# Semaphore waits carried by the scan's own instructions

## What was changed

The wait of VectorE on `s_mm` moves into the step's first transpose. The waits of TensorE on `s_ya` and `s_y` move into the first matmul of slice 0 and of slice `KA` = 5.

```diff
-        ve.wait_ge(s_mm, t)
         for k0, k1, sem in ((0, KA, s_ya), (KA, KC, s_y)):
-            ve.transpose(s_tp[:, 16 + 32 * k0:16 + 32 * k1], ps_sc[:, o + 32 * k0:o + 32 * k1])
+            tp = ve.transpose(s_tp[:, 16 + 32 * k0:16 + 32 * k1], ps_sc[:, o + 32 * k0:o + 32 * k1])
+            if k0 == 0:
+                tp._wait_ge(s_mm, t)
             ve.drain()
...
         for k in range(KC):
-            if k == 0:
-                te.wait_ge(s_ya, 2 * t)
-            if k == KA:
-                te.wait_ge(s_y, 2 * t)
             yk = prev + 2 * k + 1
             for j in range(4):
                 mm = te.matmul(ps_sc[32 * j:32 * j + 2, o:o + 256], uv_st[:, yk:yk + 17:16],
                                wrT[:, k * D + 256 * j:k * D + 256 * (j + 1)],
                                start=(k == 0), stop=(k == KC - 1), skip_group_check=True)
+                if k == 0 and j == 0:
+                    mm._wait_ge(s_ya, 2 * t)
+                if k == KA and j == 0:
+                    mm._wait_ge(s_y, 2 * t)
```

## The program it belongs to

```python
z = sigmoid(h @ Wg.T + bg)
def step(h, inp):                       # 2048 steps in a row, state (batch, 1024)
    x_t, z_t = inp
    pred_x = h @ Wr.T + br
    error = x_t - pred_x
    h_new = decay_factor * h + one_minus * (z_t * error)
    return (h_new, h_new)
_, ys = jax.lax.scan(step, h0, (x_t_first, z_t_first))
...
y = layernorm(y) @ Wo.T + bo;  x = x + ga * y
h = layernorm(x) * (1 + cb) + sb
x = x + gb * qat_lora_linear(gelu(qat_lora_linear(h, W_fc, ...)), W_proj, ...)
```

## Where the time went without the edit

| what | value |
|---|---|
| time before, median of 3 | 4711.02 us (4710.23 to 4723.77) |
| span of the profiled execution, slowest core | 4703.5 us |
| spans of the 8 cores | 4687.3 to 4703.5 us |
| granted TensorE clock, mean | 0.982 to 0.984 |
| busy: PE, PEld, DVE, ACT, POOL | 89%, 54%, 66%, 29%, 18% |
| chain that ended last: PE, DVE, issue, DVEq | 67%, 14%, 7%, 3% |
| of it the step's matmuls (L1015), transposes (L762), scans (L765) | 42%, 7%, 4% |

### Its profile

The page is one execution under the profiler, slowest core; times in us unless marked ns, Lnnn a source line. Parts: engine busy times, 40 slices in busy tenths (PEclk is TensorE's granted clock), DMA queues, the critical chain, the costliest instruction groups (busy, mean ns, idle before and its releaser), DMA issues.

```text
span 4703.5 us, 204941 instructions; the slowest of 8 cores (4687.3 to 4703.5 us)
## 1 busy us (share of the span) xinstructions
PE 4166.0 (89%) x79334; PEld 2548.7 (54%) x79334; DVE 3116.5 (66%) x16681; ACT 1368.3 (29%) x2306; POOL 823.1 (18%) x1264
## 2 busy tenths in 40 slices
PE   5757777799998989898999999999999999989896
PEld 1234454565555555565656565656565656555554
DVE  1358877767677767676677677767767677767760
ACT  1042046441414141414233241414141414121213
POOL 1211013221203030202121111112121212010202
PEclk9879999999999999999999999999999999999998
DMA  7323347523231314141323222232222232313135
GB/s 216 112 68 123 114 146 199 141 63 90 75 100 66 110 55 121 43 121 54 108 68 97 78 84 92 74 101 66 81 86 83 81 90 70 97 59 108 52 114 162
DMA packets 227371, 454.81 MB, mean 97 GB/s; under 512 B 55664, under 2 KB 56304, under 8 KB 223280
## 3 DMA queue, kind: packets, MB, share of 16 engines
q1 hardware_dynamic: 221312, 416.14, 29.0%
q0 software_dynamic: 5104, 25.55, 1.9%
HBM read 407.56 MB, written 33.55 MB: 94 GB/s over the span
## 4 chain that ended last, share of the span: by engine, by line
PE 67%; DVE 14%; issue 7%; DVEq 3%; ACT 1%; ACTq 1%; DMA 0%; POOL 0%; POOLq 0%; SPq 0%
PE ps_sc L1015 42%; PE ps_f L1117 10%; PE ps_p L1142 10%; DVE s_tp L762 7%; DVE uv_st L765 4%; DVEq L763 2%; PE ps_f L1041 2%; DVE h L715 2%; PE ps_f L1122 1%; PE ps_sc L1171 1%; ACTq L866 0%; DVEq L755 0%; DVEq L769 0%; DVE s_cst L758 0%; PE ps_f L1129 0%
## 5 line engine op out<-in xcount | busy, mean ns | idle before, releaser
L1015 PE MATMUL ps_sc<-wrT,uv_st 128*2 128x256 bf16 x65504 | 2190.9, 273 | 270.7 <-DVE uv_st L765 215.7
L1015 PEld LDWEIGHTS ps_sc<-wrT,uv_st 128*2 128x2 bf16 x65504 | 1418.0, 84 | 1082.3 <-issue 882.1
L762 DVE STREAM_TRANSPOSE s_tp<-ps_sc 128x160 f32<-128x160 f32 x4094 | 1262.1, 308 | 543.2 <-PE ps_sc L1015 538.7
L765 DVE TENSOR_TENSOR_SCAN uv_st<-s_tp,s_cst 128x10 bf16<-128x10 f32 x8188 | 1067.6, 172 | 320.3 <-issue 24.6
L1117 PE MATMUL ps_f<-actT,wring 128*128 128x256 bf16 x4096 | 586.2, 274 | 0.5
L1142 PE MATMUL ps_p<-wring,h 128*128 128x512 bf16 x2048 | 525.2, 381 | 1.2 <-DMA wring<-wqpr_h 1.0
L754 DVE TENSOR_TENSOR ps_sc<-uv_st,ps_sc 128x32 f32<-128x32 bf16 x2047 | 399.8, 195 | 183.9 <-issue 12.3
L954 ACT ACTIVATE h<-ps_f,bfc_fm,vecs 128x256 bf16<-128x256 f32 x512 | 288.7, 564 | 786.3 <-PE ps_f L1122 786.0
L758 DVE TENSOR_TENSOR s_cst<-ps_sc,uv_st 128x32 f32<-128x32 f32 x2047 | 393.2, 192 | 161.5 <-issue 10.8
L1117 PEld LDWEIGHTS ps_f<-actT,wring 128*128 128x128 bf16 x4096 | 364.4, 98 | 148.8 <-issue 110.8
L1171 PE MATMUL ps_sc<-wrT,wgT 128*128 128x192 bf16 x3066 | 340.1, 247 | 91.9 <-DVE s_cst L758 87.1
(11 more groups left out here) (184 smaller groups left out, 2305.7 us busy)
## 6 DMA issues: line engine op xcount, KB each, us to landing
wring<-wqfc_h SPq DMA_DIRECT2D x512, 256.0 KB, 2.7
wring<-wqpr_h SPq DMA_DIRECT2D x512, 256.0 KB, 2.7
h<-W_fc SPq DMA_DIRECT2D x64, 512.0 KB, 3.8
h<-W_proj SPq DMA_DIRECT2D x64, 512.0 KB, 3.9
wmodf<-wmod POOLq DMA_DIRECT2D x24, 1024.0 KB, 7.3
xg<-x SPq DMA_DIRECT2D x32, 512.0 KB, 5.8
x<-x SPq DMA_DIRECT2D x32, 512.0 KB, 6.9
out<-x SPq DMA_DIRECT2D x32, 512.0 KB, 2.9
```

The source lines that it names most:

```text
L762: ve.transpose(s_tp[:, 16 + 32 * k0:16 + 32 * k1], ps_sc[:, o + 32 * k0:o + 32 * k1])
L765: ve.tensor_tensor_scan(uv_st[:, cur + 16 * g + 2 * k0:cur + 16 * g + 2 * k1], s_tp[:, g + 32 * k0:g + 32 * k1 - 15:16], s_cst[:, 16 * g + ...
L1015: mm = te.matmul(ps_sc[32 * j:32 * j + 2, o:o + 256], uv_st[:, yk:yk + 17:16], wrT[:, k * D + 256 * j:k * D + 256 * (j + 1)], start=(k == ...
```

## Timing with the edit

The edit saved 4.4% of the run time.

| what | before | after |
|---|---|---|
| device time, median | 4717.4 us | 4515.6 us |
| range of the runs | 4710.23 to 4727.35 us | 4503.73 to 4623.23 us |
| ratio | | 0.956 [0.954, 0.959] |
| span of the profiled execution, slowest core | 4703.5 us | 4505.9 us |
| busy: PE, DVE | 89%, 66% | 91%, 69% |

A forecast was written before the change was run, and what follows sets the result against it. The prediction took a TensorE-VectorE dependence loop of 2047 steps as the bound; shorter hand-overs would save 0.06 us a step, 123 us in all, from 4711 us, giving 4590 us, range 4490 to 4705 us.

The forecast's parts named there:

- a loop of dependences between TensorE and VectorE: Whole scan: 2047 steps in a row, each 2.00 us of matmuls, transpose, scans and hand-overs, fill most of the span.
- two hand-overs: Matmuls to transpose 0.12 us and scans to next matmul 0.15 us, together 0.27 us a step; two removed waits stand there.
- a quarter to a third of each hand-over: Estimated saving from carried waits: 0.03 to 0.04 us per hand-over, some 0.06 to 0.07 us a step, 123 us in all.
- Other work does not take this back: Beside the widest filling, four 512-wide matmuls, a step could lose 0.14 us before TensorE itself is the limit.
- The third wait: Wait in the middle of TensorE's 32 matmuls: its semaphore has long moved when it comes; no saving counted.
- The feared way out: Carried waits hold back weight loads at two places a step: 0.02 us net, 4752 us; slower by over 0.3%: chance 0.13.

## Looking back

### Why the prediction was right in direction and range, and short in size

**What bounds the kernel.** The prediction said that a loop of dependences between TensorE and VectorE sets the time, once in each of some 2047 steps, with two hand-overs of 0.12 and 0.15 us in a step of 2.00 us, and that two of the waits stood in these. That was right. The main cause of the gain is that both hand-overs became shorter: from the end of the scans to the next matmul 0.055 us in place of 0.146, from the last matmul to the transpose 0.068 us less. The two make up 0.159 us. Of the last 1791 steps 674 are light, with little other work for TensorE between their matmuls and the next step's; these became 0.160 us shorter, 108 us in all. With three separate waits put back at their places, but on values one step old, and the deciding ones still carried, a light step stayed at 1.835 us and the kernel at 0.952 of the time before. So it isn't the number of instructions; it is whether the engine stands at a separate wait.

The trace shows where the time lies. Before, the wait instruction's record starts 0.040 us after the scans' end and lasts 0.051 us; the weight load starts 0.115 us after their end and the matmul 0.146. With the wait carried there is no such record, the weight load starts after 0.053 us and the matmul after 0.055. On VectorE the transpose started 0.067 us after the start of the wait's record, and that is the time saved.

The Trainium skill fits this: in Perfetto Trace Analysis, "Per-engine timelines", a TensorE or VectorE instruction is decoded and pushed into a wait queue, where its own semaphore releases it, while an instruction of the sequencer alone waits in the sequencer ahead of the next fetch. It follows that a carried wait hides the decoding, and the trace agrees, with 0.091 us on TensorE and 0.068 on VectorE.

**The term that was mis-sized.** The prediction estimated "a quarter to a third of each hand-over", summed it to 0.06 to 0.07 us a step, evenly over 2047 steps, and took 123 us. (A quarter to a third of 0.27 us is 0.07 to 0.09 us, which would have given 138 to 184 us.) Measured were 202 us. Where nothing else was in the way the saving was about six tenths of each hand-over (0.091 of 0.146 and 0.068 of 0.12 us), 0.160 us a step, over twice the estimate. In the 1117 heavy steps, beside the feed-forward's and the gate's products, it was only 0.04 to 0.05 us.

**"Other work does not take this back" was wrong.** The prediction left 0.14 us free on TensorE beside the widest filling, the four 512-wide matmuls 0.22 us apart that TensorE is given between two steps of the scan in the feed-forward's second product. But after the fourth the next step's first matmul starts 0.309 us later and not 0.214, and the true room was 0.05 us: the step stops at 1.946 us. With one of the four matmuls left out in nearly all steps of this product the step fell to 1.834 us and the kernel took 4447.74 us. With VectorE's wait alone carried the kernel's profiled span fell by 96 us, with TensorE's alone by 159, and with all by 198, not 255: the heavy steps reach their limit with either.

The Trainium skill, in TensorEngine Tiling (Array Packing), "Key Properties", says that changing the tiling mode drains TensorE. The step's matmuls use four column groups, the filling the whole array, and the trace agrees with such a cost: 0.309 us across the change against 0.214 within the filling. No run took the change of mode away by itself.

**What of it was luck.** The prediction's two errors, a saving sized too low and a limit overlooked, pulled in opposite directions. Its even sum with the measured 0.160 us would have been 328 us, or 4383 us, below its range. So that 4590 us was only 74 us off and the range held is in part luck; the steps' medians explain 157 of the 198 us by which the last 1791 steps became shorter, and the rest are long steps that it did not see.

**The third wait.** The prediction gave the wait in the middle of the 32 matmuls, ahead of matmul 21, no value, as its semaphore has long moved when TensorE comes there. That is not so even in the kernel before: in 98 to 99% of the steps the record of this wait starts 0.040 us after the second scans' end, so TensorE's queue stands at it. Matmul 21 starts 0.185 us after their end there, and a separate wait takes 0.146: it was hidden by some 0.04 us. Once the other two waits are shortened it no longer is. With this wait alone separate again, the 674 light steps took 1.88 us in place of 1.835, which is 0.046 x 674 = 31 us; the profiled span grew by 19 us.

**What the prediction did not see.** Some 41 of the 198 us come from irregular long steps. In the kernel before the matmul stream of about one step in eight has extra gaps, 49 to 60 us a core; with TensorE's waits carried it is 11 to 26 us. With only one of TensorE's two waits separate the scattered gaps did not come back, and extra, already satisfied waits did not bring them back either. With VectorE's wait alone carried they were all there, many at the same steps and the same matmuls as in the kernel before (step 652 after the second matmul, 178 ns in both; step 1142 likewise, 192 ns in both). So they need both separate waits of TensorE.

The trace also shows where they lie. Counted over all TensorE instructions (weight loads, matmuls and waits), 86 of the 88 gaps over 0.12 us on the slowest core of the kernel before, leaving out those at the wait ahead of matmul 21, come at two neighbouring places, number 186 or 187 of every 256. The DMA queue that both pages call "instruction" moves packets of 16,384 bytes, one for every 256 TensorE instructions: 165,489 instructions and 646 packets before, 161,395 and 630 after.

```profile
q8 instruction: 646, 10.58, 0.9%
q8 instruction: 630, 10.32, 1.0%
```

(The first is of the page before, the second of the page after; packets, MB, share.) So the gaps go with the borders between the blocks in which TensorE's instructions arrive. Not every border shows one: 410 fall inside the steps' matmuls, 86 of them with such a gap. That carried waits let TensorE's queue run ahead and bridge the border would fit, but no run tests it, and the cause stays open.

**The feared way out.** A matmul that carries its wait could have broken the overlap with its neighbours. It did not: 32 matmuls start within 0.774 us in both kernels, and the first matmul now follows its weight load by 2 ns and not by 31.

### What to carry to other kernels

Where two engines hand a result to each other in a tight loop, let the first instruction that needs it carry the wait; it was worth 0.07 to 0.09 us at each hand-over here, and nothing where the wait was satisfied well before the engine came to it. Before multiplying a saving by the number of steps, find for each kind of step what the other limit is. Where an engine does other work between two steps, count from the start of that work to the first instruction of the next step, and not by the spacing inside it. And judge a wait that looks hidden by the timing after the change: shortening the waits around it can uncover it.

### What the runs showed of the hardware

- A separate wait ahead of a matmul or a transpose costs 0.091 us on TensorE and 0.068 us on VectorE when the engine stands at it, and nothing measurable when it was satisfied before. On TensorE 0.062 us of it lie ahead of the weight load (0.115 against 0.053 us after the scans' end) and 0.029 us between that and its matmul (31 against 2 ns).
- From the start of a 512-wide matmul of the whole array to that of the first four-column-group matmul are 0.309 us, 0.095 more than between two of the former (0.214).
- TensorE's instructions arrive in packets of 16,384 bytes, 256 instructions each (646 packets for 165,489). With both of TensorE's waits separate the matmul stream has scattered gaps, 49 to 60 us a core, and 86 of the 88 over 0.12 us on the slowest core lie at one place in every 256 instructions; with one of the waits carried few are left (11 to 26 us a core with both carried). The cause is open.
